# Attention block: a shift straight after the block maxima, the turn of the maxima ahead of the output projection, and three orders of issue changed with it

### Which function is being tuned?

```python
q, k, v = rope(layernorm(x) @ wq.T), rope(ctx @ wk.T), ctx @ wv.T
scores = einsum('bhnqd,bhnkd->bhnqk', q, k) * sqrt(16)      # band |q - k| <= 64 only
out = softmax(scores) @ v
x = x + tanh(g_xattn) * (out @ wo.T + wo_b)
g = layernorm(x) @ w_router                                 # 16 experts, top 2
x = x + tanh(g_ffn) * moe(layernorm(x), g)
```

### Which lines change?

On VectorE, `shift_of(s, 1)` and `keep_logits(s - 2)` come straight after `partial_max(s, 1)`, ahead of `norm_stats(s + 3)`. On TensorE, `turn_max(s, 1)` goes ahead of the first half of the output projection, and the second half goes behind `subtract_max(s, 1)`. Also on TensorE, `normed2_t` and `inputs_t` each go ahead of the second values unit instead of behind it. On ScalarE, `copy_out_t(s, 0)` goes behind `copy_normed2_t(s - 2)`. No operation is added or removed.

```diff
--- before.py
+++ after.py
@@ -541,11 +541,12 @@
             if s.real:
                 for i in range(4):
                     exp_unit(s, 0, i)
-                copy_out_t(s, 0)
             if s.beyond == 0:
                 weight_heads(8, 10)
             if (s - 2).real:
                 copy_normed2_t(s - 2)
+            if s.real:
+                copy_out_t(s, 0)
             if (s + 1).real:
                 key_head(s + 1)
                 query_head(s + 1)
@@ -790,12 +791,11 @@
             route_early(s)
             if s.real:
                 partial_max(s, 1)
-            if (s + 3).real:
-                norm_stats(s + 3)
-            if s.real:
                 shift_of(s, 1)
             if (s - 2).real:
                 keep_logits(s - 2)
+            if (s + 3).real:
+                norm_stats(s + 3)
             if (s - 1).real:
                 residual(s - 1)
             if s.real:
@@ -1000,10 +1000,10 @@
             if s.real:
                 subtract_max(s, 0)
                 values_unit(s, 0, 0)
-                values_unit(s, 0, 1)
             if (s - 2).real:
                 normed2_t(s - 2)
             if s.real:
+                values_unit(s, 0, 1)
                 values_unit(s, 0, 2)
                 values_unit(s, 0, 3)
                 scores(s, 1)
@@ -1011,22 +1011,23 @@
                 value_projection(s + 1)
             if (s - 2).real:
                 router(s - 2)
+            if s.real:
+                turn_max(s, 1)
             if (s - 1).real:
                 output_projection(s - 1, 0)
-            if s.real:
-                turn_max(s, 1)
+            if (s - 2).real:
+                logits_t(s - 2)
+            if s.real:
+                subtract_max(s, 1)
             if (s - 1).real:
                 output_projection(s - 1, 1)
-            if (s - 2).real:
-                logits_t(s - 2)
-            if s.real:
-                subtract_max(s, 1)
+            if s.real:
                 untranspose(s, 0)
                 values_unit(s, 1, 0)
-                values_unit(s, 1, 1)
             if (s + 2).real:
                 inputs_t(s + 2)
             if s.real:
+                values_unit(s, 1, 1)
                 values_unit(s, 1, 2)
                 values_unit(s, 1, 3)
             if quad(s, 8):
```

More of the change, by code:

```diff
@@ L1013, in step @@
                 router(s - 2)
-            if (s - 1).real:
-                output_projection(s - 1, 0)
             if s.real:
@@ L1018, in step @@
             if (s - 1).real:
-                output_projection(s - 1, 1)
+                output_projection(s - 1, 0)
             if (s - 2).real:
@@ L1023, in step @@
                 subtract_max(s, 1)
+            if (s - 1).real:
+                output_projection(s - 1, 1)
+            if s.real:
                 untranspose(s, 0)
                 values_unit(s, 1, 0)
-                values_unit(s, 1, 1)
             if (s + 2).real:
```

### What did one profiled run look like?

How to read it: one execution, slowest core, us unless ns; L and a number is a source line. 1 busy time by engine, 2 the same in 40 slices (tenths; PEclk the granted TensorE clock), 3 DMA queues, 4 the chain that set the end, 5 groups by cost and what they waited for, 6 DMA issues and landing times. The chain is left out here.

```text
span 1664.2 us, 50836 instructions
## 1 busy us (share of the span) xinstructions
PE 1465.3 (88%) x16928; PEld 1198.7 (72%) x16928; DVE 1409.7 (85%) x3262; ACT 1158.7 (70%) x2289; POOL 970.6 (58%) x1478
## 2 busy tenths in 40 slices
PE   3899999999999999999999999999739999999990
PEld 3677677676767667676767767677429999999990
DVE  3688988988888898888889888888857899999973
ACT  3677777777777777777777777777626777767750
POOL 3566566566566656666665666566320566666666
PEclk9999999999999999999999999999858999999995
DMA  3124512211221121122112112211013899999987
GB/s 102 52 90 122 166 65 66 93 63 63 78 80 63 63 95 63 63 76 82 63 63 94 64 63 73 85 63 59 33 48 116 284 321 317 322 314 315 322 280 216
DMA packets 137543, 210.47 MB, mean 126 GB/s; under 512 B 16624, under 2 KB 69872, under 8 KB 137456
## 3 DMA queue, kind: packets, MB, share of 16 engines
q1 hardware_dynamic: 106736, 142.29, 26.5%
q0 software_dynamic: 12288, 33.57, 6.6%
q10 hardware_dynamic: 18432, 33.56, 5.5%
HBM read 125.47 MB, written 83.89 MB: 126 GB/s over the span
## 5 line engine op out<-in xcount | busy, mean ns | idle before, releaser
L596 DVE TRANSPOSE_TENSOR_REDUCE part_max<-ST 128x16 f32<-128x512 f32 x512 | 320.9, 683 | 35.1 <-PE ST L843 31.3
L425 ACT ACTIVATE probs_t<-ST 128x512 f32<-128x512 f32 x512 | 264.3, 603 | 32.1 <-PE ST L858 32.1
L870 PE MATMUL PO<-probs_t,v_aug 128*32 128x128 f32 x4096 | 194.0, 285 | 67.6 <-ACT probs_t L425 47.5
L870 PEld LDWEIGHTS PO<-probs_t,v_aug 128*32 128x32 f32 x4096 | 89.6, 109 | 160.0 <-ACT probs_t L425 142.6
L1203 POOL DMA_INDIRECT first<-eo_d,code x128 | 125.5, 980 | 133.1 <-DMA eo_d<-eo 78.5
L336 POOL TENSOR_TENSOR k_rot<-k_cos,k_sin 128x256 f32<-128x256 f32 x64 | 47.0, 734 | 244.5 <-DVE k_sin L634 244.5
L466 ACT ACTIVATE at_hi<-F 128x512 fp32r<-128x512 f32 x64 | 38.2, 597 | 189.9 <-PE F L890 189.9
L1326 PE MATMUL GU<-we_hi,s_hi 128*128 128x256 f32 x512 | 155.3, 303 | 0.0
L1203 POOL DMA_INDIRECT second<-eo_d,code x128 | 122.6, 958 | 42.4 <-issue 31.7
L1327 PE MATMUL GU<-we_hi,s_lo 128*128 128x256 f32 x512 | 144.9, 283 | 0.0
L1328 PE MATMUL GU<-we_lo,s_hi 128*128 128x256 f32 x512 | 144.9, 283 | 0.0
(11 more groups left out here) (155 smaller groups left out, 5510.9 us busy)
## 6 DMA issues: line engine op xcount, KB each, us to landing
eo_d<-eo ACTq DMA_DIRECT2D x128, 256.0 KB, 3.9
x_in_sb<-x SPq DMA_DIRECT2D x64, 256.0 KB, 2.8
c_in_sb<-ctx_t SPq DMA_DIRECT2D x64, 256.0 KB, 2.9
xr_sb<-x SPq DMA_DIRECT2D x64, 256.0 KB, 4.1
x_d<-x SPq DMA_DIRECT2D x64, 256.0 KB, 4.2
xn_d<-xn SPq DMA_DIRECT2D x64, 256.0 KB, 4.3
raw<-xn_d SPq DMA_DIRECT2D x64, 256.0 KB, 4.4
xr<-x_d SPq DMA_DIRECT2D x64, 256.0 KB
```

Of the source, the lines that this page charges most:

```text
L425: act.activation(probs_t[:, b, i].rearrange("p j q -> p (j q)"), ST[i][:], ACT.Exp) \
L596: dve.tensor_reduce(part_max[:, i, 0], ST[i][:].rearrange("p (c l) -> p c l", l=32), AX_X, ALU.max, apply_transpose=True).then_inc(M["part ...
L870: last = pe.matmul(PO[32 * j:32 * j + 32, i * SEQ:(i + 1) * SEQ], v_aug[:, n.par, b, head], probs_t[:, b, i, j], start=True, stop=True)
```

### What were the times without the change?

| | |
|---|---|
| time, median of 3 | 1663.25 us (1663.19 to 1664.76) |
| profiled execution | 1666.03 us, span 1664.2 us |
| busy over the span | PE 88%, VectorE (DVE) 85%, ScalarE (ACT) 70%, GpSimd (POOL) 58% |
| window 600 to 800 us, busy | PE 183.70, DVE 178.18, ACT 150.73, POOL 122.14 us; granted TensorE clock 1.00 |
| same window, weight load of `values_unit` (L870) waiting for an exponential (L425) | 27.5 us in 66 waits, longest 1.1 |
| same window, weight load of `subtract_max` (L858) waiting for `shift` (L607) | 6.8 us in 22 waits, longest 0.5 |
| same window, `xt_lo` (L624) waiting for `xt_hi` (L437) | 6.2 us in 11 waits, longest 0.6 |
| same window, `rden` (L615) waiting for `untranspose` (L884) | 3.2 us in 11 waits, longest 0.4 |

### What happened to the run time?

Run time went down by 1.3%.

The changed kernel takes 1643.35 us (median of 4 runs, 1639.64 to 1645.89) against 1664.01 us before (median of 4, three of which are the runs of the table above), a ratio of 0.987 with a 95% interval of 0.9846 to 0.9895. That is 20.7 us, or 0.33 us for each of some 62 pairs. The profiled execution is the quickest of the four runs (1639.64 us, span 1637.9 us against 1664.2 us), and that of the kernel before was 2 us above its median, so the rows show more gain than the medians do, 26.3 us instead of 20.7.

A forecast was written before the change was run, and what follows sets the result against it. The second half's chain from block maxima to next scores was taken to set the pace; a subtraction 0.45 us earlier, half paid back, gave about 0.26 us a pair, 16 us over some 62 pairs: 1647 us, range 1632 to 1661.

The forecast's parts named there:

- The reduction was put 3.0 us behind the start of the maxima and the subtraction 4.05 us: Second half of a step: reduction starts near 702.75 and subtraction near 703.8 on the old timeline, some 0.45 us earlier.
- TensorE was to wait about 0.4 us at the turn and 0.35 us at the shift: TensorE, second half: some 0.4 us waiting for the maxima; about 0.35 us idle because one projection half cannot fill the shift wait.
- Half of this was to be paid back: Between subtraction and values: half of the 0.45 us is lost; the last values unit ends 0.2 to 0.3 us sooner.
- The forecast of 0.26 us a pair: Sum of the gain, nearly all in the second half: about 0.26 us a pair, over some 62 pairs 16 us.
- The first half was to shrink hardly at all: First half of a step: VectorE works from 708.80 to 717.58 us without an idle gap, so removed TensorE waits buy little.
- The moved projection half was to cover the first exponential, and the moved transposes the second: TensorE behind the subtraction: second projection half fills the wait for the first exponential, moved transposes that for the second.
- The strongest way to the other side: VectorE: residual waits for a projection ending some 1.5 us later, delaying the next maxima 0.1 us a pair, giving 1669 us.
- VectorE's spare time: VectorE was taken to be idle only 1 to 1.5 us a pair, so a late residual could make it late.

### Why was the prediction right?

The prediction said 1647 us, within 1632 to 1661, and the kernel took 1643.35 us against 1664.01 us before (ratio 0.987, 0.9846 to 0.9895).

**The main cause.** In the second half of each step, the next scores wait for a chain: block maxima, turn, reduction, shift, subtraction, four exponentials, values. The change starts the subtraction sooner in that chain. It brings it from 4.53 and 4.60 us behind the start of the maxima (short steps, and the long ones that end a loop body) to 3.99 and 4.01 us, and gives back 0.23 and about 0.1 us between the subtraction and the next scores. That makes the second half of a short step 0.30 us shorter and that of a long one 0.51 us, 0.42 us a pair with the little that the first half gives. Over all pairs but the first, the profiled execution gains 22.1 us, against 20.7 us between the medians.

Three runs show that the subtraction is what counts. With VectorE's old order and all else changed it stayed at 4.53 us, and the kernel took 1676.7 us, slower than before. With the second projection half ahead of it and all else changed it was at 4.49 to 4.57 us, and the kernel took 1667.6 us. With the reordered values units, transposes and copy taken back it stayed at 3.99 us, and the kernel took 1646.1 us. Across all nine kernels traced, the second half of a long step takes 9.61 us or more where the subtraction is late and 9.12 to 9.23 us where it is early.

The moves need not all stand together for most of the gain. With VectorE's order changed and the values units, transposes and copy reordered, and the turn and both projection halves in their old places, the kernel took 1648.9 us. That gain is in the short steps, where the subtraction comes 0.21 us sooner and the scores follow it 0.18 us sooner (3.09 instead of 3.27 us). Its long steps gain nothing. The early turn with the split projection is what shortens the long steps.

**The reduction was put 3.0 us behind the start of the maxima and the subtraction 4.05 us, some 0.45 us earlier than before.** Right, and a little low. Measured are 2.92 and 3.99 us in the short step. The prediction did not look at the long step: there the subtraction was at 4.60 us before, so it gained 0.59 us.

**TensorE was to wait about 0.4 us at the turn and 0.35 us at the shift.** At the turn the profile shows 0.63 us in the short step and 0.36 us in the long one. Counted as the prediction did, from where the projection used to begin (0.56 us behind the router's start), the 0.63 us are 0.43 us, so this was right. At the shift TensorE waits 0.23 us in the short step and 0.25 us in the long one; this wait was over-counted, since the transpose of the logits also stands in it.

**Half of this was to be paid back.** This is the term that was mis-sized. In the short step the projection half behind the subtraction costs 0.23 us of 0.54 us, nearly half. In the long step it costs only 0.06 to 0.1 us of 0.59 us, and the prediction took both steps for one kind. The forecast of 0.26 us a pair was too low for this reason; two steps gain 0.83 us. Over all pairs 16 us were forecast and 20.7 us came. One part of the long step can be named: the gap ahead of the next scores, in which the profile shows nothing that TensorE waits for, is 0.34 to 0.38 us before and 0.20 us after. What fills it is open; no run isolated it. One further part is outside this sum and was luck: the first step is 3.6 us shorter in the profiled execution after the change, where the granted clock stayed at 1.00; before, it was 0.50 for 6 us of that step. How much of the 3.6 us is the clock, and whether the other executions had the same, is not on record.

**The first half was to shrink hardly at all.** Right: 8.78 us before, 8.73 us after, and 9.01 and 9.02 us in the first half that follows a long step. VectorE works through both without a gap. In the 9.01 us one it is also late: its maxima start 1.48 us behind the scores where they start 1.25 us behind them elsewhere. In the 8.78 us one they start at 1.25 us, so there the chain is as tight as VectorE, and no run tells which of them holds it.

**The moved projection half was to cover the first exponential, and the moved transposes the second.** Right as a description, but the second move is worth little once the first is there. Alone, the reordered values units, transposes and copy gave 0.9953 (0.9939 to 0.9968). Taken back from the whole change, they cost 2.7 us, within the overlap of the intervals. The projection half already makes TensorE reach the values when the exponentials are nearly done, so both fill one wait. Without the moved projection they do count: with VectorE's order and this reordering alone the kernel took 1648.9 us, a ratio of 0.9903, which is close to the product of the two single ratios (0.9952 and 0.9953).

**The strongest way to the other side** was that the residual would wait for the late projection half and make VectorE late. This did not happen. In the changed kernel the residual shows no wait, since the input statistics, 0.75 and 0.25 us, are done in that time. Nor did it happen where the residual does wait: with VectorE's old order and all else changed it waits 1.52 us, yet the next maxima start 1.25 us behind the scores, as elsewhere. That kernel ends at 1676.7 us because the projection half then stands behind a subtraction that is no earlier. The prediction also put VectorE's spare time at 1 to 1.5 us a pair; by its busy time in the window of 11 pairs it was 2.0 us.

**What the experiments corrected.** An early turn is no gain by itself. Moved ahead of the projection it makes TensorE wait 0.64 us for the maxima. If both projection halves then stand between turn and subtraction, some 1.4 us of matmuls, the subtraction is back at 4.49 to 4.57 us. Before the runs the second half's place was put at 0.1 to 0.2 us a pair, 6 to 12 us; it cost 24 us. Moving the transpose of the logits ahead of the second half, so that VectorE found it at once, left the time at 1669.7 us, with the subtraction at 4.72 us: the late subtraction is enough to lose the gain, though what the late logits cost by themselves stays open. The other way round, an early shift on VectorE with the turn in its old place leaves VectorE idle 0.79 to 1.01 us for the turn, and gains 7.6 us only.

The Trainium skill, "PSUM — Partial Sum Buffer", section "Engine vs sequencer instructions", says that the queues of VectorE and ScalarE are strictly first in, first out. This case's traces agree: the reduction at 706.87 us stood behind statistics that it did not need, and no other VectorE instruction ran during the residual's wait of 1.52 us. The Trainium skill, "Perfetto Trace Analysis", section "Optimization Strategy" (under "Identifying Performance Opportunities"), advises finding the gaps of the most contended engine, and the semaphore behind each, and making that dependency start sooner. The wait for the shift was such a gap, and the advice holds, with one limit that the runs show: starting the shift sooner on VectorE alone gained 0.5%, and VectorE then idled 0.79 us for a turn that stood behind the projection in TensorE's order.

### What carries over to other kernels?

Where a chain crosses two engines with fixed orders, look at both ends of each link. Here the statistics had to leave VectorE's end before an earlier turn on TensorE could pay. Give the engine that now waits earlier other work for the time, cut so that its pieces fit the gaps: one projection half of 0.7 us on either side of the subtraction gave 1643 us, while both behind an early turn lost the whole gain. Look at every kind of step before choosing: the early turn gains 0.49 us in the long steps and costs 0.09 us in the short ones. And measure the moves both alone and left out: two parts gave 0.5% each alone and 1.0% together, and all moves but one of these made the kernel 0.8% slower, where all together gave 1.3%.

### What did the hardware show that was not expected?

At the end of the loop body, before the first scores of the next pair, TensorE's weight loads show an idle time for which the profile names no releaser. It differs between kernels that have the same instructions there: 0.20 us in the changed kernel, 0.34 to 0.38 us before, 0.52 to 0.56 us with only the values units, transposes and copy reordered, 0.64 us with both projection halves ahead of the subtraction. Work that ends sooner ahead of it only makes it longer: with that reordering alone the scores still follow the subtraction by 3.75 to 3.79 us, as before. What they wait for is open.

In the first step the granted TensorE clock was 0.50 (1.2 GHz) from 50 to 56 us in the profiled execution of the kernel before, after TensorE had waited 1.96 us for the shift. It stayed at 1.00 in the kernel after, where this wait was 1.31 us; but with VectorE's order alone the wait was 1.31 us too, and the clock fell to 0.50 all the same. So the length of this wait alone does not tell whether the clock falls. The first step differs by 3.6 us between the two kernels, which holds what the clock cost and what the earlier subtraction gained.
